# An orientation-pooling and spectral-mixing kernel: neighbour sums on GpSimd, weight setup ahead of the tiles, border additions on VectorE, fewer dummy matmuls

## The chip, the cores and the metric

One Trainium2 chip, all 8 cores; each core computes one image of the batch with the same program. The metric is the device time of one execution, in microseconds (us), of the slowest core.

## The reference

The input is `x`, 8 images of 64x64 pixels and 16 channels. Two stages follow each other. What matters of the first one, which the change touches:

```
h     = relu(conv3x3(x, w3) + b3)                  # 8 hidden channels
theta = pi * sigmoid(conv1x1(h, w1) + b1)          # one angle a pixel
pool(vx, vy) = mean over t = -4..4 of x, sampled bilinearly at (y + t*vy, x + t*vx), clamped at the border
r     = relu([pool(cos, sin), pool(-sin, cos)] @ wr + br)      # 32 -> 8 channels
w     = sigmoid(r @ we + be)                       # 8 -> 2 x 16
out   = (w[:16] + w[16:]) * x
```

The second stage is a layer norm, a 2D Fourier transform over 64x64, a gelu of a 64x64 matrix on real and imaginary parts, the inverse transform, a residual, a second layer norm and a depthwise 3x3 convolution between two projections. Its weights `te`, `fc`, `b1`, `b2`, `fe` are combined with each other on the chip before they are used; here that is called the setup.

## The kernel before, in words

Pooling is linear, so the kernel first projects `x` by `wr` to 8 channels (`projected`, the tile `projp`, line 531 evicts it) and pools those. 128 partitions hold two directions times 64 rows, the free axis 64 pixels times 8 channels (512). A sample at (a, b) pixels from the centre, with its three mirror images, is one **tile** of the list `TILES`: 19 of them, tile 0 = (0, 1), tile 1 = (1, 1), tile 2 = (0, 2), then the rest. `near_sum[n]` and `near_diff[n]` are sums and differences of `projp` shifted by n pixels to either side: n = 1 by VectorE out of PSUM (lines 684 and 692, the last pixel by ScalarE), n = 2, 3, 4 by GpSimd (`neighbours`, lines 443 and 444). TensorE turns them into tiles with 64x64 matmuls, two for the tangent half (`from_tangent`, the upper row group of the array) and two for the normal half (`from_normal`, the other row group). The loop over `TILES` on TensorE issues the tangent half of tile s and then the normal half of tile s - 1, so the two run side by side in what the text calls a **slot**. `TURNED_BANKS` says which PSUM bank a tile goes to; before a bank is written again, TensorE waits until the earlier tile has left it. The first `KEPT` = 12 tiles are copied to SBUF by ScalarE (`keep`, line 531), the others are read from PSUM. VectorE multiplies every tile with a weight (line 772, 20 products, in the order of `PRODUCTS`), the weights being made before from hat functions of the angle (lines 695 to 758). TensorE then adds the products in PSUM (`folded`, 20 matmuls of 128x64 by 512, two run side by side). All matmuls have the line number 855.

Pixels near the left and right border are dealt with apart, on small tiles: `ends_ps` on TensorE, `side_v` on VectorE (line 691), a long chain on GpSimd (lines 454 to 505) with `side_far` and a relu of ScalarE in its middle, border values that went out to DRAM and back (`border`), the products `side_m` (line 494), their additions `side_r` and `ends` (lines 498 to 505, semaphore `side_done`), and at last ten matmuls into the same sum. The eviction to `part` (semaphore `sums_ps`) closes this stage.

Between the folds TensorE also does the setup (three small matmuls into `setup_ps`, read by ScalarE at lines 593 to 595: `hb1`, `mix`, `hb2`), the gate bias (four matmuls of 64x64 by 512 with the constant `be`) and `dc`, a matmul on `hb1`. `keep_clock(n)` issues n matmuls of 128x128 zeros into a bank that nobody reads; each matmul shows as two instructions, since an f32 matmul makes two passes. Each engine runs its own list in the order written. The DMA queue of SyncE (SP) is one list as well: `win` in two halves, `place`, `turn`, two small writes of zeros, `late` (all the weights of the setup and later), `masks`, `img`, `spec`.

## Time and profile before

| what | value |
|---|---|
| median of 3 runs | 93.8 us (93.79 to 94.01) |
| the profiled execution, its own time | 93.7 us |
| its span, slowest core (core 2) | 91.9 us |
| spans of the 8 cores | 91.1 to 91.9 us |
| TensorE busy | 84.3 us of the span, 92% |
| VectorE, ScalarE, GpSimd busy | 45.2, 36.6, 32.3 us |
| end chain, share of the span | TensorE 81%, VectorE 10%, ScalarE 4% |

The span runs from the first to the last instruction of a core, the execution's time has 1.8 us more around it. Rows of the trace have the start in us from the span's start, the time in us, the engine (PE = TensorE, PEld its weight loads, DVE = VectorE, ACT = ScalarE, POOL = GpSimd, SPq = the queue of SyncE), the line of the kernel, the operation, output and inputs with their sizes, and the number of instructions merged; in brackets the engine's idle time before it and what ended it. All rows are of core 2.

### The profile page before, as it was taken

To read this page: it belongs to the slowest core of one execution; us is meant where nothing else is said; L and a number is where in the kernel's file an instruction comes from. 1 tells how busy PE (TensorE), PEld (TensorE's weight loads), DVE (VectorE), ACT (ScalarE), POOL (GpSimd) and SP (SyncE) were. 2 spreads that over 40 slices of the span, in tenths; PEclk is the share of its full clock that TensorE was granted. 3 is DMA by queue.
4 is the path that set the end of the run, shared out by engine and by line. 5 is a ranking of instruction groups with operands and counts; after the bars stand their busy time and mean duration, and the time that the engine had idled before them with its cause. 6 is when DMAs were issued, how large, how long until landed. Compare 5 with 4: busy or idle time off the path is not lost.

```text
span 91.9 us, 2149 instructions; the slowest of 8 cores (91.1 to 91.9 us)
## 1 busy us (share of the span) xinstructions
PE 84.3 (92%) x900; PEld 56.3 (61%) x900; DVE 45.2 (49%) x114; ACT 36.6 (40%) x77; POOL 32.3 (35%) x58
## 2 busy tenths in 40 slices
PE   5998999999999999999999789968999999799950
PEld 5965893555335423434587678953899899756510
DVE  0000879799949999100014757552083764640320
ACT  4102045776779200201137445455713733532130
POOL 7400029979991789988820500000000000000000
PEclk9999999999999999999999999999999999999999
DMA  2979930050000000000000000000000000000022
GB/s 40 231 162 325 241 139 6 2 71 22 4 0 7 0 0 7 0 4 0 4 0 0 0 7 0 0 0 0 7 0 0 7 0 0 7 0 0 0 57 57
DMA packets 2286, 3.23 MB, mean 35 GB/s; under 512 B 1040, under 2 KB 1424, under 8 KB 2276
## 3 DMA queue, kind: packets, MB, share of 16 engines
q1 hardware_dynamic: 2132, 3.00, 13.4%
q8 instruction: 7, 0.11, 0.5%
q10 hardware_dynamic: 144, 0.09, 0.4%
q14 instruction: 3, 0.02, 0.1%
HBM read 2.81 MB, written 0.28 MB: 34 GB/s over the span
## 4 chain that ended last, share of the span: by engine, by line
PE 81%; DVE 10%; ACT 4%; issue 2%; ACTq 0%
PE bank L855 80%; DVE st L805 1%; DVE near_sum L684 1%; DVE x L786 1%; DVE st L789 1%; PE bank L1046 1%; DVE kept L815 1%; ACT projp L531 1%; ACT prod L531 1%; ACT prod L608 1%; DVE near_diff L692 1%; DVE tab L688 1%; ACT st L619 1%; ACT hid L539 1%; DVE st L811 1%
## 5 line engine op out<-in xcount | busy, mean ns | idle before, releaser
L855 PE MATMUL bank<-clock_zeros 128*128 128x128 f32 x124 | 19.5, 309 | 1.0 <-DVE clock_zeros L657 1.0
L855 PEld LDWEIGHTS bank<-clock_zeros 128*128 128x128 f32 x124 | 17.0, 214 | 2.5 <-issue 1.2
L855 PE MATMUL bank<-near_sum,turn_c 64*64 64x512 f32 x60 | 17.3, 593 | 0.2 <-DVE near_diff L692 0.2
L855 PE MATMUL bank<-near_diff,turn_c 64*64 64x512 f32 x60 | 17.4, 593 | 0.0
L855 PEld LDWEIGHTS bank<-near_sum,turn_c 64*64 64x64 f32 x60 | 6.5, 132 | 7.6 <-issue 4.7
L855 PE MATMUL bank<-prod,place_c 128*64 128x512 f32 x40 | 9.5, 602 | 0.0
L531 ACT ACTIVATE kept<-bank 128x512 f32<-128x512 f32 x12 | 7.2, 597 | 3.3 <-PE bank L855 3.3
L855 PE MATMUL bank<-projp,turn_c 64*64 64x512 f32 x16 | 8.2, 602 | 0.0
L855 PE MATMUL bank<-near_sum,place_c 64*64 64x512 f32 x16 | 8.1, 598 | 0.0
L772 DVE TENSOR_TENSOR prod<-kept,bank 128x512 f32<-128x512 f32 x12 | 7.8, 681 | 0.0
L531 ACT ACTIVATE prod<-bank 128x256 f32<-128x256 f32 (+1 forms) x10 | 4.3, 429 | 7.8 <-PE bank L855 6.9
L443 POOL TENSOR_TENSOR near_sum<-projp 128x512 f32<-128x512 f32 x3 | 3.8, 1272 | 10.0 <-ACT projp L531 10.0
L855 PE MATMUL bank<-spec_c,prod 128*64 128x64 f32 (+1 forms) x224 | 7.1, 221 | 0.2 <-DVE prod L371 0.2
L855 PEld LDWEIGHTS bank<-spec_c,prod 128*64 128x64 f32 (+1 forms) x224 | 6.6, 129 | 0.4 <-ACT prod L531 0.3
L855 PEld LDWEIGHTS bank<-near_diff,turn_c 64*64 64x64 f32 x60 | 6.5, 132 | 0.0
L855 PE MATMUL bank<-zT,cw 112*128 112x256 f32 (+1 forms) x18 | 5.7, 459 | 0.1
L855 PEld LDWEIGHTS bank<-prod,place_c 128*64 128x64 f32 x40 | 2.5, 136 | 5.2 <-issue 4.5
L777 DVE TENSOR_SCALAR rT<-bank,late_w 128x128 f32<-128x128 f32 x1 | 0.4, 351 | 9.7 <-PE bank L855 9.7
L855 PEld LDWEIGHTS bank<-zT,cw 112*128 112x128 f32 x18 | 3.2, 189 | 2.6 <-issue 2.4
L382 DVE COPY prod<-bank 64x256 f32<-64x256 f32 x6 | 2.5, 422 | 4.3 <-PE bank L855 4.2
L855 PEld LDWEIGHTS bank<-late_w,prod 128*128 128x128 f32 x32 | 3.6, 192 | 0.8 <-ACT prod L630 0.8
L772 DVE TENSOR_TENSOR prod<-bank,weights 128x512 f32<-128x512 f32 x6 | 4.1, 686 | 0.0
(168 smaller groups left out, 135.7 us busy)
## 6 DMA issues: line engine op xcount, KB each, us to landing
late_w<-in_late SPq DMA_DIRECT2D x1, 968.0 KB, 6.2
spec_c<-in_spec SPq DMA_DIRECT2D x1, 416.0 KB, 8.4
win<-in_win SPq DMA_DIRECT2D x2, 198.0 KB, 3.4
turn_c<-in_turn SPq DMA_DIRECT2D x1, 256.0 KB, 5.8
img<-in_img SPq DMA_DIRECT2D x1, 256.0 KB, 7.9
out<-prod SPq DMA_DIRECT2D x2, 128.0 KB, 2.3
border<-border_scratch SPq DMA_DIRECT2D x2, 72.0 KB, 3.2
front_w<-in_front ACTq DMA_DIRECT2D x1, 89.0 KB, 3.3
```

The lines of the kernel that those rows point to most:

```text
L382: return copy(dst, Z_ps[q][64 * kxh:64 * kxh + 64, :].rearrange("p (n r c i) -> p n r c i", n=8, r=2, i=2)[:, :, ri])
L443: pl.tensor_tensor(near_sum[:, n - 1, :], shifted(n), shifted(-n), ALU.add).then_inc(S("far_added"), 1)
L531: copy = lambda dst, src, **kw: act.activation(dst, src, ACT.Copy, **kw)
L539: act.activation(hid[:, :, :].rearrange("p j y -> p (j y)"), conv_ps, ACT.Relu, bias=K("b3")).then_inc(S("hid_sb"), 1)
L608: act.activation(tg[:, 32 * h:32 * h + 32, :, :].rearrange("p x s c -> p (x s c)"), gate_ps[h][:, :], ACT.Tanh, scale=0.5).then_inc(S("tg_ ...
L619: act.activation(st[:, 4, :], st[:, 3, :], ACT.Abs_reciprocal_sqrt).then_inc(S(f"ln{i}_root"), 1)
L684: v.scalar_tensor_tensor(out=near_sum[:, 0, inner], in0=proj_ps[:, KR:], scalar=1.0 / LENGTH, in1=shifted(-1)[:, inner], op0=ALU.mult, op1 ...
L688: v.tensor_tensor(tab[:, :, :, :], line.unsqueeze(2).to_broadcast([P, 2, T, W]), K("taps").unsqueeze(1).unsqueeze(3).to_broadcast([P, 2, T ...
L692: v.scalar_tensor_tensor(out=near_diff[:, 0, inner], in0=proj_ps[:, KR:], scalar=1.0 / LENGTH, in1=shifted(-1)[:, inner], op0=ALU.mult, op ...
L772: v.tensor_tensor(pixels(prod[:, 1 + s, :]), pixels(turned), by_channel(weight), ALU.mult).then_inc(S("prod_made"), 1)
L786: v.scalar_tensor_tensor(out=x2[:, half, :], in0=sq[:, half, :], scalar=0.5, in1=img[:, half, :], op0=ALU.mult, op1=ALU.mult).then_inc(S(" ...
L855: mm = lambda o, l, rhs, start=True, stop=True: pe.matmul(o, l, rhs, start=start, stop=stop, skip_group_check=True)
```

## The change

1. The six dummy matmuls of `KEEP_PROJ` go, and `KEEP_TURN` falls from 3 to 1. The projection is then one run.
2. `near_sum[1]` (index 0) is made by GpSimd, ahead of `neighbours(2)`; the VectorE instruction and one copy of ScalarE go. On VectorE `near_diff[1]` stands ahead of the `side_v` clamp. Tiles 1 and 2 trade places, so the order is (0, 1), (0, 2), (1, 1).
3. The setup's three matmuls move from behind ten folds to ahead of the tiles (bank 5 in place of bank 2), with their three ScalarE evictions. The load of `late` is issued ahead of the writes of zeros; `masks` has its own semaphore. `dc` and the gate bias stay behind folds, `dc` now behind 14, the gate bias behind it. The matmuls `ends_ps` move into the tile loop, between slot 1 and slot 2.
4. The banks of the tiles are dealt anew: bank 0 joins the rotation, four banks in place of three for most of it.
5. The additions behind `side_m` move from GpSimd to VectorE, behind all 20 products. ScalarE makes one of the nine `side_far` pieces after the last kept tile on its own, the others in the same order as before.

```diff
@@ -46,8 +46,10 @@
...
 TILES = [(a, b) for n in range(1, T + 1) for a, b in [(AXIS, n), (n, n)] + [q for m in range(1, n) for q in ((n, m), (m, n))] if (a, b) != (T, T)]
-TURNED_BANKS = [7, 4, 5, 6, 0, 7, 5, 6, 0, 7, 5, 6, 7, 5, 6, 1, 2, 7, 5]
+TILES[1], TILES[2] = TILES[2], TILES[1]
+TURNED_BANKS = [7, 4, 0, 5, 6, 7, 0, 5, 6, 7, 0, 5, 6, 7, 5, 1, 2, 6, 7]
 KEPT = 12
+SIDE_FROM = 11
...
@@ -55,7 +57,7 @@
...
 KEEP_Z = 5
-KEEP_START, KEEP_PROJ, KEEP_TURN, KEEP_NEAR, KEEP_PART, KEEP_NORM = 10, 3, 3, 1, (2, 1), ((8, 6, 8), (4, 2, 6))
+KEEP_START, KEEP_TURN, KEEP_NEAR, KEEP_PART, KEEP_NORM = 10, 1, 1, (2, 1), ((8, 6, 8), (4, 2, 6))
...
@@ -329,7 +331,7 @@
...
         conv_ps, z_ps, ends_ps, proj_ps = bank[5][:, 0:4 * W], bank[5][:, 4 * W:5 * W], bank[5][:, 5 * W:5 * W + 2 * DEPTH], bank[6]
-        turned_ps, setup_ps = [bank[i] for i in TURNED_BANKS], bank[2]
+        turned_ps, setup_ps, dc_ps = [bank[i] for i in TURNED_BANKS], bank[5], bank[2][:, 0:2 * HID]
...
@@ -390,12 +392,12 @@
...
             sp.dma_start(turn_sb[:, :], turn_in).then_inc(S("turn_loaded"), 16)
+            sp.dma_start(late_sb[:, :], late_in).then_inc(S("late_loaded"), 16)
             for d in range(2):
...
                 sp.dma_start(pads, zeros_in[d]).then_inc(S("pads_out"), 16)
-            sp.dma_start(late_sb[:, :], late_in).then_inc(S("late_loaded"), 16)
-            sp.dma_start(masks_sb[:, :], masks_in).then_inc(S("late_loaded"), 16)
+            sp.dma_start(masks_sb[:, :], masks_in).then_inc(S("masks_loaded"), 16)
             sp.dma_start(img[:, :, :].rearrange("p x c -> p (x c)"), img_in).then_inc(S("img_loaded"), 16)
...
@@ -444,6 +446,7 @@
...
             pl.wait_ge(S("proj_sb"), 1)
+            pl.tensor_tensor(near_sum[:, 0, :], shifted(1), shifted(-1), ALU.add).then_inc(S("next_added"), 1)
             neighbours(2)
...
@@ -494,20 +497,11 @@
...
                                        border[:, q, :].rearrange("p (j k) -> p j k", k=KR).unsqueeze(2).to_broadcast([P, ND, DEPTH, KR]), ALU.mult)
-            step(ins)
-            step(pl.tensor_tensor(side_r[:, :, :, :], side_m[:, 0:2, :, :], side_m[:, 2:4, :, :], ALU.add))
-            for n in (4, 2, 1):
-                step(pl.tensor_tensor(side_r[:, :, 0:n, :], side_r[:, :, 0:n, :], side_r[:, :, n:2 * n, :], ALU.add))
-            pl.tensor_tensor(side_r[:, 0, 0, :], side_r[:, 0, 0, :], side_r[:, 0, ND - 1, :], ALU.add).then_inc(S("side_done"), 1)
-            for h in range(2):
-                rows, at = slice(64 * h, 64 * h + 64), (0, 64 - DEPTH)[h]
-                pl.wait_ge(S("side_done"), h + 1)
-                pl.tensor_tensor(ends[rows, :, at:at + DEPTH].rearrange("p k s -> p s k"), side_r[rows, 1, 0, :].rearrange("p (s k) -> p s k", k=KR),
-                                 side_r[rows, 1, ND - 1, :].rearrange("p (s k) -> p s k", k=KR), ALU.add).then_inc(S("side_done"), 1)
-
+            ins.then_inc(S("side_m_made"), 1)
             pl.wait_ge(S("side_done"), 3)
-            pl.wait_ge(S("late_loaded"), 32)
+            pl.wait_ge(S("late_loaded"), 16)
+            pl.wait_ge(S("masks_loaded"), 16)
             step(pl.tensor_tensor(feg[:, :], K("fe"), K("g2").to_broadcast([P, HID]), ALU.mult))
...
@@ -544,12 +538,16 @@
...
-            pad_sum, pad_diff = near_sum[:, 0, (W - 1) * KR:], near_diff[:, 0, (W - 1) * KR:]
+            pad_diff = near_diff[:, 0, (W - 1) * KR:]
             act.wait_ge(S("proj_sb"), 1)
-            copy(pad_sum, shifted(-1)[:, (W - 1) * KR:])
             copy(pad_diff, shifted(-1)[:, (W - 1) * KR:], scale=-1.0).then_inc(S("near_pads"), 1)
...
             act.activation(line, turn[:, :, :], ACT.Abs).then_inc(S("line_made"), 1)
+            act.wait_ge(S("late_loaded"), 16)
+            act.wait_ge(S("setup_ps"), 1)
+            act.activation(hb1[:, :], setup_ps[0:HID, 64:64 + P], ACT.Identity, bias=K("b_te")).then_inc(S("hb1_sb"), 1)
+            act.activation(mix[:, :], setup_ps[:, 0:2 * HID], ACT.Copy, scale=K("g1")).then_inc(S("mix_sb"), 1)
+            copy(hb2[:, :], setup_ps[:, 192:192 + HID]).then_inc(S("hb2_sb"), 1)
...
@@ -582,20 +580,19 @@
...
                 keep(s)
-            act.wait_ge(S("side_t_made"), 1)
-            side_far(-T, T + 1)
-            act.wait_ge(S("side_far"), 1)
+                if s == SIDE_FROM:
+                    act.wait_ge(S("side_t_made"), 1)
+                if s >= SIDE_FROM:
+                    side_far(s - SIDE_FROM - T, s - SIDE_FROM - T + 1)
+            side_far(KEPT - SIDE_FROM - T, T + 1)
+            act.wait_ge(S("side_far"), 1 + KEPT - SIDE_FROM)
             flat = side_h[:, :, :].rearrange("p j n -> p (j n)")
...
-            act.wait_ge(S("late_loaded"), 32)
-            act.wait_ge(S("setup_ps"), 1)
-            act.activation(hb1[:, :], setup_ps[0:HID, 64:64 + P], ACT.Identity, bias=K("b_te")).then_inc(S("hb1_sb"), 1)
-            act.activation(mix[:, :], setup_ps[:, 0:2 * HID], ACT.Copy, scale=K("g1")).then_inc(S("mix_sb"), 1)
-            copy(hb2[:, :], setup_ps[:, 192:192 + HID]).then_inc(S("hb2_sb"), 1)
+            act.wait_ge(S("masks_loaded"), 16)
             act.wait_ge(S("dc_ps"), 1)
             act.wait_ge(S("dcrow_clear"), 1)
-            act.activation(dcrow[:, 0:2 * HID], setup_ps[:, 256:256 + 2 * HID], ACT.Copy, scale=K("dc_mask")[:, 0:1]).then_inc(S("dcrow_sb"), 1)
+            act.activation(dcrow[:, 0:2 * HID], dc_ps, ACT.Copy, scale=K("dc_mask")[:, 0:1]).then_inc(S("dcrow_sb"), 1)
...
@@ -681,15 +678,14 @@
...
             v.wait_ge(S("proj_sb"), 1)
-            v.scalar_tensor_tensor(out=near_sum[:, 0, inner], in0=proj_ps[:, KR:], scalar=1.0 / LENGTH, in1=shifted(-1)[:, inner], op0=ALU.mult, op1=ALU.add).then_inc(S("near_made"), 1)
             v.wait_ge(S("turn_made"), 1)
...
                             K("taps").unsqueeze(1).unsqueeze(3).to_broadcast([P, 2, T, W]), ALU.mult).then_inc(S("tab_made"), 1)
+            v.scalar_tensor_tensor(out=near_diff[:, 0, inner], in0=proj_ps[:, KR:], scalar=1.0 / LENGTH, in1=shifted(-1)[:, inner], op0=ALU.mult, op1=ALU.subtract).then_inc(S("near_made"), 1)
             v.wait_ge(S("ends_ps"), 1)
             v.tensor_scalar(side_v[:, :, 1, :], ends_ps.rearrange("p (i s) -> p i s", i=2), 1.0, -1.0, ALU.min, ALU.max).then_inc(S("side_v_made"), 1)
-            v.scalar_tensor_tensor(out=near_diff[:, 0, inner], in0=proj_ps[:, KR:], scalar=1.0 / LENGTH, in1=shifted(-1)[:, inner], op0=ALU.mult, op1=ALU.subtract).then_inc(S("near_made"), 1)
...
@@ -771,8 +767,18 @@
...
-
-            v.wait_ge(S("late_loaded"), 32)
+            v.wait_ge(S("ends_clear"), 1)
+            v.wait_ge(S("side_m_made"), 1)
+            step(v.tensor_tensor(side_r[:, :, :, :], side_m[:, 0:2, :, :], side_m[:, 2:4, :, :], ALU.add))
+            for n in (4, 2, 1):
+                step(v.tensor_tensor(side_r[:, :, 0:n, :], side_r[:, :, 0:n, :], side_r[:, :, n:2 * n, :], ALU.add))
+            v.tensor_tensor(side_r[:, 0, 0, :], side_r[:, 0, 0, :], side_r[:, 0, ND - 1, :], ALU.add).then_inc(S("side_done"), 1)
+            for h in range(2):
+                rows, at = slice(64 * h, 64 * h + 64), (0, 64 - DEPTH)[h]
+                v.tensor_tensor(ends[rows, :, at:at + DEPTH].rearrange("p k s -> p s k"), side_r[rows, 1, 0, :].rearrange("p (s k) -> p s k", k=KR),
+                                side_r[rows, 1, ND - 1, :].rearrange("p (s k) -> p s k", k=KR), ALU.add).then_inc(S("side_done"), 1)
+
+            v.wait_ge(S("late_loaded"), 16)
             v.wait_ge(S("rT_ps"), 1)
...
@@ -889,19 +895,27 @@
...
-            keep_clock(KEEP_PROJ, bank[7])
-            projected(PROJ_FIRST, NW // 2)
-            keep_clock(KEEP_PROJ, bank[7])
-            projected(NW // 2, NW).then_inc(S("proj_ps"), 1)
+            projected(PROJ_FIRST, NW).then_inc(S("proj_ps"), 1)
...
             keep_clock(KEEP_TURN, bank[7])
+            pe.wait_ge(S("late_loaded"), 16)
+            pe.wait_ge(S("tanh_sb"), 1)
+            mm(setup_ps[:, 0:2 * HID], K("te_t"), K("fc"))
+            mm(setup_ps[0:HID, 64:64 + P], K("te"), K("b1").to_broadcast([C, P]))
+            mm(setup_ps[:, 192:192 + HID], K("b2").to_broadcast([C, P]), K("fe16")).then_inc(S("setup_ps"), 1)
             pe.wait_ge(S("place_loaded"), 16)
-            pe.wait_ge(S("turn_made"), 1)
-            for i in range(2):
-                for rows, y in ((lower, 0), (upper, H - DEPTH)):
-                    ins = mm(ends_ps[rows, DEPTH * i:DEPTH * i + DEPTH], turn[rows, i, :], fold[rows, y:y + DEPTH])
-            ins.then_inc(S("ends_ps"), 1)
+
+            def border_ends():
+
+                pe.wait_ge(S("turn_made"), 1)
+                for made in ("mix_sb", "hb1_sb", "hb2_sb"):
+                    pe.wait_ge(S(made), 1)
+                for i in range(2):
+                    for rows, y in ((lower, 0), (upper, H - DEPTH)):
+                        ins = mm(ends_ps[rows, DEPTH * i:DEPTH * i + DEPTH], turn[rows, i, :], fold[rows, y:y + DEPTH])
+                ins.then_inc(S("ends_ps"), 1)
+
             sums, differences = (K(n).rearrange("p (n y) -> p n y", n=T) for n in ("sums", "differences"))
...
@@ -943,10 +957,14 @@
...
             pe.wait_ge(S("turn_loaded"), 16)
-            pe.wait_ge(S("near_pads"), 1)
             for s, (a, b) in enumerate(TILES):
-                if max(a, b) == 1:
-                    pe.wait_ge(S("near_made"), 1 + (a != AXIS))
+                if s == 2:
+                    border_ends()
+                if max(a, b) == 1 and a == AXIS:
+                    pe.wait_ge(S("next_added"), 1)
+                elif max(a, b) == 1:
+                    pe.wait_ge(S("near_pads"), 1)
+                    pe.wait_ge(S("near_made"), 1)
                 else:
...
@@ -957,7 +975,7 @@
...
                 elif turned_ps[s] is proj_ps:
-                    pe.wait_ge(S("near_made"), 2)
+                    pe.wait_ge(S("near_made"), 1)
                 elif turned_ps[s] is bank[1]:
...
@@ -968,19 +986,15 @@
...
             pe.wait_ge(S("kept_sb"), KEPT)
-            folded(10)
+            folded(14)
             pe.wait_ge(S("prod_made"), 2 + PRODUCTS.index(16))
-            pe.wait_ge(S("late_loaded"), 32)
-            mm(setup_ps[:, 0:2 * HID], K("te_t"), K("fc"))
-            mm(setup_ps[0:HID, 64:64 + P], K("te"), K("b1").to_broadcast([C, P]))
-            mm(setup_ps[:, 192:192 + HID], K("b2").to_broadcast([C, P]), K("fe16")).then_inc(S("setup_ps"), 1)
+            pe.wait_ge(S("hb1_sb"), 1)
+            mm(dc_ps, hb1[:, :], K("fc")[0:HID, :]).then_inc(S("dc_ps"), 1)
+            pe.wait_ge(S("prod_made"), 2 + PRODUCTS.index(17))
+            pe.wait_ge(S("masks_loaded"), 16)
             for cols in (lower, upper):
...
                     mm(gate_ps[h][cols, :], K("half_of")[rows, cols], K("be")[rows, :], True, False)
-            folded(4)
-            pe.wait_ge(S("hb1_sb"), 1)
-            pe.wait_ge(S("hb2_sb"), 1)
-            mm(setup_ps[:, 256:256 + 2 * HID], hb1[:, :], K("fc")[0:HID, :]).then_inc(S("dc_ps"), 1)
             folded(len(TILES) - 1 - folds)
...
             for k in range(KR):
```

## Rows read from the trace of the kernel before

**Rows 1.** The chain that ended last (start us, us, what), two pieces before the products
```profile
12.63 0.61 ACT projp L531
...
15.39 33.96 PE bank L855 x254
```

**Rows 2.** Timeline of TensorE up to the first tile
```profile
1.04 4.63 PE L855 MATMUL bank<-clock_zeros 128*128 128x128 f32 x20 [1.04 <-DVE clock_zeros L657]
...
8.85 0.94 PE L855 MATMUL bank<-clock_zeros 128*128 128x128 f32 x6
9.72 0.89 PE L855 MATMUL bank<-front_w,win 96*64 96x32 f32 x24
10.54 0.94 PE L855 MATMUL bank<-clock_zeros 128*128 128x128 f32 x6
11.40 1.12 PE L855 MATMUL bank<-front_w,win 96*64 96x32 f32 x32
12.46 0.94 PE L855 MATMUL bank<-clock_zeros 128*128 128x128 f32 x6
13.32 0.40 PE L855 MATMUL bank<-place_c,turn 64*64 64x5 f32 x8
13.65 0.49 PE L855 MATMUL bank<-clock_zeros 128*128 128x128 f32 x2
14.09 0.62 PE L855 MATMUL bank<-near_sum,place_c 64*64 64x512 f32 x1
```

**Rows 3.** Timelines of VectorE and GpSimd between the angle and the hats
```profile
12.60 0.29 DVE L680 SCALAR_TENSOR_TENSOR turn<-bank,v 128x128 f32<-128x128 f32 x1
...
15.96 1.16 DVE L700 TENSOR_SCALAR hats<-bank 128x512 f32<-128x512 f32 x2
...
18.37 0.23 DVE L730 SCALAR_TENSOR_TENSOR bank<-bank,hat_own 128x64 f32<-128x64 f32 x1 [0.47 <-ACT kept L531]
...
13.31 1.27 POOL L443 TENSOR_TENSOR near_sum<-projp 128x512 f32<-128x512 f32 x1 [10.01 <-ACT projp L531]
```

**Rows 4.** SP's issues of zeros and late weights; landings (KB, us) of two loads
```profile
2.56 1.42 SPq L396 DMA_DIRECT2D border_scratch<-in_zeros  x2
4.02 0.39 SPq L397 DMA_DIRECT2D late_w<-in_late  x1
...
late_w<-in_late SPq DMA_DIRECT2D x1, 968.0 KB, 6.2
spec_c<-in_spec SPq DMA_DIRECT2D x1, 416.0 KB, 8.4
```

**Rows 5.** Timelines in the tile stream: two evictions six slots apart, first bank wait
```profile
19.37 0.60 ACT L531 ACTIVATE kept<-bank 128x512 f32<-128x512 f32 x1 [0.26 <-PE bank L855]
...
24.52 0.60 ACT L531 ACTIVATE kept<-bank 128x512 f32<-128x512 f32 x1 [0.26 <-PE bank L855]
...
25.26 0.61 PE L855 MATMUL bank<-near_sum,place_c 64*64 64x512 f32 x1
```

**Rows 6.** Timeline of TensorE behind the tiles
```profile
32.75 4.51 PE L855 MATMUL bank<-prod,place_c 128*64 128x512 f32 x20
37.19 1.10 PE L855 MATMUL bank<-late_w 64*128 64x64 f32 x6
38.22 1.09 PE L855 MATMUL bank<-late_w,masks 64*64 64x512 f32 x8
...
43.23 1.09 PE L855 MATMUL bank<-place_c,ends 128*64 128x64 f32 x16
```

**Rows 7.** Timelines of GpSimd and VectorE: border additions, last products
```profile
37.85 1.71 POOL L498 TENSOR_TENSOR side_r<-side_m 128x720 f32<-128x720 f32 x1
...
41.95 0.62 POOL L505 TENSOR_TENSOR ends<-side_r 64x40 f32<-64x40 f32 x2
...
35.30 1.88 DVE L772 TENSOR_TENSOR prod<-kept,bank 128x512 f32<-128x512 f32 x3
```

**Rows 8.** Windows: length, busy us of PE, PEld, DVE, ACT, POOL, granted clock, DMA
```profile
60.31:62.37 2.06, 1.06 (x8) 0.89 (x9) 1.21 (x3) 1.18 (x3) 0.00 (x0) 1.00 0.00 0
```

## The prediction, made before the changed kernel was run

> **What bounds the kernel now.** I read the chain of waits first, then TensorE's timeline along it, then the other engines only where that timeline has a hole. The chain goes through the eviction of the projection and then stays on TensorE from 15.39 for 33.96 us without a break [rows 1]. In this stretch nobody is worth speeding up but TensorE: a matmul taken out of it is time gained, a wait elsewhere is worth nothing. Ahead of it the chain is: hidden layer, projection on TensorE, eviction, near sum, line, near difference, first full slot. Two of the pieces there are dummies: 6 instructions from 8.85 to 9.72 and 6 from 10.54 to 11.40, both ahead of the end of the projection at 12.46 [rows 2]. VectorE makes the angle meanwhile and is ready at 12.89 [rows 3], so angle and projection end nearly together.
>
> The slot is the unit of the tile stream: evictions six slots apart start at 19.37 and 24.52 [rows 5], 5.15 / 6 = 0.858 us a slot. From the first full slot (15.39) to the folds (32.75, rows 6) stand 19 slots, 16.30 us, in 17.36: 1.06 are lost, some 0.4 because the normal halves run behind the tangent halves, the rest to banks. The first bank wait is tile 12, which waits for the eviction of tile 9: that ends at 25.12 and the tile starts at 25.26 [rows 5], where eleven slots behind 15.39 would have been 24.83. Two more such waits follow; together I put them at 0.65.
>
> **The change part by part, on core 2.**
>
> Dummies of the projection: 0.87 + 0.86 = 1.73 leave. The projection itself takes 0.82 + 1.06 = 1.88 and so ends at 8.85 + 1.88 = 10.73, the eviction runs from 10.90 to 11.50 in place of 12.63 to 13.23 [rows 1, 2].
>
> Near sum on GpSimd: an op of the same size takes 1.27 and starts 0.08 behind the eviction, the next start is 1.23 later [rows 3], the first of six such ops. So near_sum 1 is there at 11.58 + 1.27 = 12.85 and tile 0 starts at about 12.9, where it started at 14.09 [rows 2]. near_sum 2, which tile 1 needs in its new place, is there at 14.08; slot 1 starts at 14.13. On VectorE's side the line follows the angle: 12.89, line and products with the taps to 13.9, near_diff 1 at 14.5. It is needed only in slot 2, so the trade of tiles hides it. Slot 1 starts 15.39 - 14.13 = 1.26 earlier; this is less than 1.73 as GpSimd's second op is late next. The chain of GpSimd gets one op longer but starts 1.73 earlier, so n = 3 and 4 come 0.5 earlier than before and are never waited for.
>
> Setup ahead of the tiles: one dummy (0.29) and three matmuls, 1.03 from 37.19 to 38.22 [rows 6], from 10.73 to 12.05. They fit ahead of 12.9: cost nothing, with 0.85 to spare. Cover gone: if `late` came later than 11.9 the tiles would move. It was issued at 4.02 and landed 6.2 later, at 10.2 [rows 4]; issued at 2.56, in the place of the writes of zeros, I take it between 8.8 and 10.2, and as the bound above 12.4, from the old issue with the 8.4 of the slowest load [rows 4]: the setup would end at 13.4, tile 0 start at 13.5 and slot 1 at 14.4, 0.3 later. The load also stands nearer behind `win`, which the first matmuls wait for; I take nothing, bounded by 0.8 to both sides, the distance between the cores' spans (91.1 to 91.9), as the page doesn't show when `win` landed. The three evictions (0.8 us of ScalarE) lie between line (13.2) and the taps (13.9), and cost 0.1.
>
> ends_ps in the stream: 8 instructions, 0.33 from 13.32 to 13.65 [rows 2], now behind slot 1: +0.33, all of it on the path. Behind it on VectorE wait the clamp and everything for the weights: the hats start at about 16.3 in place of 15.96, later by 0.35. VectorE idles 0.47 at 18.37 for the second kept tile [rows 3], which covers this; the products start as before and, no longer waiting for tile 12, end at about 35.8 in place of 37.18 [rows 7].
>
> Banks: tiles 3 to 13 go four banks round. The evictions of tiles 1 to 5 will come late, back to back at 0.6 from about 17.7, since ScalarE's taps 3 and 4 still wait for the hats; they have caught up by tile 6 and tile 6 needs bank 0 (tile 2) at 18.85, when it is just free. I take 0.1 lost in place of 0.65.
>
> So slot 1 at 14.13, 16.30 for 19 slots, 0.33 for ends_ps, 0.4 for the skew, 0.1 for banks: the folds start at 31.3 in place of 32.75, **1.45 earlier**.
>
> Behind the tiles: setup leaves, 1.03 and the 0.14 of waiting ahead of it (ten folds end at 32.75 + 10 x 0.43 = 37.05, the setup starts at 37.19). dc stays, the gate bias stays with its 1.09 [rows 6]. The folds stay 20 at 0.43. **1.17 less.** The border matmuls then come at 43.23 - 1.45 - 1.17 = 40.6.
>
> Border additions on VectorE: on GpSimd they run from 37.85 to 42.57 [rows 7], so if they stayed they would now be late: their start moves up with the last kept tile, by about 1.3, to 36.5, and their end would be 41.2. On VectorE three products of 512 elements take 1.88, 0.6 from start to start and 0.68 each [rows 7], so 720 take 0.9, 320, 160, 80 and 40 about 0.5, 0.3, 0.25 and 0.2, the two last 0.35: 2.5. VectorE is free at 35.8, starts at 36.5, ends at 39.0, 1.6 ahead of need. It costs nothing; should GpSimd's chain not move at all, it ends at 40.3 and still is not late. GpSimd's own last work, for weights needed past 62, ends earlier than now.
>
> All that follows `sums_ps` is unchanged and moves as a block. **Sum: 1.45 + 1.17 = 2.6 us.** The profiled execution took 93.7 us (span 91.9 and 1.8 around it), so 91.1; the median, 93.8, stands 0.1 above it, so I expect 91.1 to 91.2 and say 91.1.
>
> **The clock.** From 12.05 to 12.9 and at 13.9 TensorE will now stand idle, and real work fills some 1 of the 2.1 us ahead of slot 1. The nearest row: from 60.31 to 62.37 TensorE was busy for 1.06 of 2.06 us, granted 1.00, the higher of its levels (2.4 GHz) [rows 8], and the matmuls behind it ran at full pace. So I take no cost. The Trainium skill (TensorE: Matmul & The Clock Gate, "A second HAM failure mode: psum-queue depth-cycling") warns that frequent short idles between groups of matmuls can make the clock fall and rise again; by that rule taking out dummies is the danger here, and the time would be that of the last rival, 93.4 or more, in place of 91.1.
>
> **The rivals.**
>
> Evictions late: ScalarE has the setup's evictions and taps ahead of the kept tiles. If they are half a us later than I have them, the four banks don't help: 0.55 of the bank gain goes and 0.5 more, 92.2. For it: the eviction of tile 2 is just in time. Against: ScalarE idles 0.26 in each slot [rows 5] and catches up.
>
> Start tied elsewhere: the change doesn't do what it says, the tiles start no earlier, as the angle (12.89) sets the start and not the projection. Then only the 1.17 behind the tiles is left: 92.5. Against: tile 0 needs nothing of the angle.
>
> `late` late: 0.3 lost, 91.4.
>
> The clock falls (slower than before): the first 20 dummies took 4.63 us, 0.232 each, against 0.145 for those at 8.85 [rows 2]; I read this as the slow level, though the record of the granted clock doesn't show it. At half the pace a slot takes 1.7. A stretch of 4.6 us costs 2.3: 93.4, hardly a gain. The point where it decides is 2.6 us lost, 5.2 us at half pace, three slots at 1.7. Two such stretches cost 4.6: 95.7. The slowest of eight cores counts, so one core is enough.
>
> **How the numbers follow.** Forecast 0.64, with a range of its own from 90.4 to 91.9 (no skew and no bank wait, 0.7 together; to the other side `late`, `win` and half a us in the stream). Evictions 0.16, start tied 0.04, `late` 0.05, clock 0.11, of which over half ends slower. What a measurement of this kernel can tell from no change is about 0.3%, 0.28 us. Faster by more 0.90, within 0.04, slower 0.06. The range reaches from 90.3 to 92.6 and leaves out the clock and the ends of the others.
>
> **What would show it.** Right: projection evicted at 10.9, tile 0 at 12.9, slot 1 at 14.1, the folds' first matmul near 31.3, twenty-eight fold instructions in one row, setup's matmuls ahead of 12.1, the border additions on VectorE in 2.5 us with their end ahead of TensorE's arrival at 40.6. Wrong: fold start past 32, a hole on TensorE ahead of the border matmuls, tile matmuls more than 0.45 apart in the same quarter, a first matmul moved by `win`, or the block behind `sums_ps` longer than before.

## The result, and the profile of the kernel after

The kernel after takes 94.97 us (median of 20 runs, 93.91 to 95.88) where the kernel before takes 93.86 (20 runs, 93.59 to 94.01): ratio 1.0051, 95% interval 1.0028 to 1.0074. It is slower, and the forecast of 91.1 missed by 3.9 us. (Ratios leave out the executions of a kernel that are more than 1.5% above its fastest or in which one die is slower at a lower clock, so for a kernel that loses more of the clock in some executions than in others the ratio stands lower than the medians say, here 1.0051 against 1.012.) Its executions form two groups of ten, 93.91 to 94.63 us and 95.31 to 95.88, and the median lies in the gap between them.

The first view is that of the cores: span and mean granted clock of TensorE (die 0 is cores 0 to 3). Here are the best and the slowest core.

```profile
core 1: 90.9 us, clock 0.981
...
core 4: 93.7 us, clock 0.942
...
die 0 (median of its cores): 92.1 us, clock 0.960
die 1 (median of its cores): 92.1 us, clock 0.963
```

In the profiled execution of the kernel before no core was below 0.99. Here none is above 0.981, in any of the 20 executions (160 core spans). The two groups differ in the slowest core: in each execution of the longer group some core has 0.940 to 0.942, as core 4 here, and in the shorter group none is below 0.954. The page of core 4 says where, in 40 slices of 2.34 us:

```profile
PE   5998599999999999999999789968999999899960
PEld 5958463636554542332676778964699899755510
...
PEclk9999855559999999999999999999999999999998
```

The clock falls once, in the fifth slice, stays at half for four, comes back and holds to the end. The row of TensorE's busy share has a dent in the same slice. Windows of core 4 (length, busy us of PE, PEld, DVE, ACT, POOL, granted clock, DMA share, GB/s):

```profile
10.00:11.00 1.00, 0.14 (x2) 0.00 (x0) 0.90 (x4) 0.64 (x2) 0.49 (x1) 1.00 1.01 312
11.00:12.00 1.00, 0.78 (x3) 0.66 (x4) 0.90 (x4) 0.00 (x0) 1.00 (x2) 0.53 0.57 205
...
18.00:20.00 2.00, 2.00 (x13) 0.93 (x10) 1.85 (x7) 0.84 (x3) 1.30 (x5) 0.50 0.00 0
20.00:22.00 2.00, 2.00 (x17) 0.83 (x10) 1.90 (x10) 1.25 (x3) 1.91 (x3) 0.67 0.00 0
```

0.50 is the lower of the two levels, 1.2 GHz in place of 2.4. It lasts from 11 to about 21.3 us. The timeline of TensorE on core 4 answers to [rows 2]:

```profile
7.92 1.80 PE L861 MATMUL bank<-front_w,win 96*64 96x32 f32 x56
9.65 0.49 PE L861 MATMUL bank<-clock_zeros 128*128 128x128 f32 x2
11.22 1.80 PE L861 MATMUL bank<-late_w 64*128 64x64 f32 x6 [1.08 <-DMA late_w<-in_late]
12.95 0.80 PE L861 MATMUL bank<-clock_zeros 128*128 128x128 f32 x2
13.68 1.11 PE L861 MATMUL bank<-near_sum,place_c 64*64 64x512 f32 x1
...
17.14 0.55 PE L861 MATMUL bank<-place_c,turn 64*64 64x5 f32 x5
```

The projection is done at 9.72, three groups of dummies are one, and the setup stands 1.08 us before `late` is there. From then on everything takes longer, up to twice as long: the setup's six instructions 1.80 in place of 1.10 [rows 6], a tile's matmul 1.11 in place of 0.62 [rows 2]. The chain of waits of core 4 answers to [rows 1]:

```profile
2.57 8.61 DMA late_w<-in_late
11.18 0.04 issue
11.22 39.88 PE bank L861 x263
```

It no longer goes through the projection at all: the transfer of `late` sets the start. It was issued 1.45 us earlier than in the kernel before [rows 4], but took 8.61 us in place of 6.1 on this core, so it landed 1.1 us later. Four of the eight cores (0, 3, 4, 5) waited for it, 0.84 to 1.25 us. Not every fall begins with this wait: core 2 had no wait for it, and its first tile's matmul takes 1.08 us as well.

The parts that were meant to be shorter are shorter. Behind the tiles, core 1, answering to [rows 6]:

```profile
32.92 6.23 PE L861 MATMUL bank<-prod,place_c 128*64 128x512 f32 x28
...
39.44 1.09 PE L861 MATMUL bank<-late_w,masks 64*64 64x512 f32 x8
...
42.23 1.09 PE L861 MATMUL bank<-place_c,ends 128*64 128x64 f32 x16
```

From the first fold to the border matmuls 9.31 us, before 10.48: 1.17 less, as summed. And the border additions on VectorE, core 4, answering to [rows 7]:

```profile
40.81 0.91 DVE L772 TENSOR_TENSOR side_r<-side_m 128x720 f32<-128x720 f32 x1 [0.92 <-POOL side_m L497]
41.76 1.13 DVE L774 TENSOR_TENSOR side_r<-side_r 128x320 f32<-128x320 f32 x3
42.92 0.20 DVE L775 TENSOR_TENSOR side_r<-side_r 128x40 f32<-128x40 f32 x1
43.04 0.47 DVE L778 TENSOR_TENSOR ends<-side_r 64x40 f32<-64x40 f32 x2
```

2.7 us from 40.81 to 43.51 (predicted 2.5), and TensorE needs them at 44.99. So the parts behind the tiles do what they should; what went wrong lies between 9.7 and 21.3 us.

### The profile page after: what moved, and what is told of

Same layout as the page of the kernel before. It is cut to its first block, busy times and chain, and to the rows that moved or that the text cites. A ratio compares the mean times of both kernels' runs of the same rounds, so it can differ in the third digit from the quotient of the medians.

```text
span 93.7 us, 2121 instructions; the slowest of 8 cores (90.9 to 93.7 us)
## 1 busy us (share of the span) xinstructions
PE 85.0 (91%) x884; PEld 56.4 (60%) x884; DVE 47.2 (50%) x120; ACT 36.6 (39%) x76; POOL 29.2 (31%) x52
## 4 chain that ended last, share of the span: by engine, by line
PE 74%; DMA 9%; DVE 7%; ACT 3%; SPq 2%; issue 2%
PE bank L861 73%; DMA late_w<-in_late 9%; DVE st L811 1%; DVE x L792 1%; DVE st L795 1%; PE bank L1060 1%; DVE kept L821 1%; ACT prod L525 1%; ACT prod L605 1%; ACT st L616 1%; DVE st L819 1%; DVE st L818 1%; DVE st L814 1%; DVE st L817 1%; ACT prod L642 1%
## 5 line engine op out<-in xcount | busy, mean ns | idle before, releaser
L861 PE MATMUL bank<-near_diff,turn_c 64*64 64x512 f32 x60 | 18.0, 642 | 0.0
L861 PE MATMUL bank<-near_sum,turn_c 64*64 64x512 f32 x60 | 18.0, 642 | 0.0
L861 PE MATMUL bank<-clock_zeros 128*128 128x128 f32 x108 | 16.8, 307 | 1.0 <-DVE clock_zeros L654 1.0
L861 PEld LDWEIGHTS bank<-clock_zeros 128*128 128x128 f32 x108 | 14.7, 213 | 2.5 <-issue 1.2
L861 PE MATMUL bank<-near_sum,place_c 64*64 64x512 f32 x16 | 10.0, 832 | 0.0
L861 PE MATMUL bank<-projp,turn_c 64*64 64x512 f32 x16 | 9.9, 833 | 0.0
L861 PEld LDWEIGHTS bank<-near_sum,turn_c 64*64 64x64 f32 x60 | 7.1, 143 | 3.8 <-issue 2.1
L861 PEld LDWEIGHTS bank<-near_diff,turn_c 64*64 64x64 f32 x60 | 7.0, 143 | 3.9 <-issue 3.7
L491 POOL TENSOR_TENSOR side_w<-side_h,side_e 128x864 f32<-128x864 f32 x1 | 2.0, 2026 | 6.2 <-ACT side_h L590 6.2
```

What stands on the lines that cost most here:

```text
L491: step(pl.tensor_tensor(side_rows, side_h[:, :, :], side_e[:, :, :, :].rearrange("p q s t -> p (q s t)").unsqueeze(1).to_broadcast([P, ND, ...
L861: mm = lambda o, l, rhs, start=True, stop=True: pe.matmul(o, l, rhs, start=start, stop=stop, skip_group_check=True)
```

## The experiments

All are timed against the kernel before on the same chip. "The clock is lost" below means a mean granted clock of 0.981 or less for a core's whole span; for the kernel before that was 2 of 456 core spans in these comparisons. Unless it is said otherwise an edit is made to the kernel after.

**1. Fill the holes.** Five more dummies: three behind the projection, one ahead of tile 0, one between tiles 0 and 1.

```diff
-KEEP_START, KEEP_TURN, KEEP_NEAR, ... = 10, 1, 1, ...
+KEEP_START, KEEP_TURN, KEEP_NEAR, ... = 10, 4, 2, ...
                 from_tangent(s)
+                if s == 0:
+                    keep_clock(1, bank[0])
```

> The changed kernel with five dummy matmuls put back where TensorE waits anyway: three more behind the projection, one more ahead of the first tile, one between tiles 0 and 1. Theory A (the change's 2.6 us are there, the clock eats them: TensorE had too little to do between the projection and the tiles): granted clock 0.99 or more on all cores, time 91.0 to 91.8 us. Rival B (the clock falls because of something else, such as the denser stream of real matmuls): clock stays at 0.94 to 0.98 and the time at 94 to 95.5. Rival C (the clock is mended, but the late weights hold the setup on some cores): clock 1.00, 92 to 92.6.

Measured: 93.25 us (7 runs), ratio 0.9944 (0.9923 to 0.9965); clock lost on 6 of 56 core spans in place of all. Dummies alone, which add work, take 1.7 us off. But the spans of the cores that keep the clock are 90.1 to 91.4, not the 89.3 that the forecast needs. The timeline of core 1 shows a second loss:

```profile
16.53 1.28 POOL L446 TENSOR_TENSOR near_diff<-projp 128x512 f32<-128x512 f32 x1
16.68 1.19 DVE L692 TENSOR_SCALAR hat_own<-tab 128x64 f32<-128x64 f32 x1
17.95 1.15 DVE L696 TENSOR_SCALAR hats<-bank 128x512 f32<-128x512 f32 x2
...
18.68 0.77 ACT L560 ACTIVATE bank<-tab,place_c 128x256 f32<-128x256 f32 x2 [1.94 <-DVE hats L696]
...
19.39 2.04 ACT L525 ACTIVATE kept<-bank 128x512 f32<-128x512 f32 x4
...
20.59 0.61 PE L861 MATMUL bank<-near_sum,place_c 64*64 64x512 f32 x1 [0.61 <-ACT kept L525]
```

TensorE stands 0.61 us before tile 6 until ScalarE has evicted tile 2 (0.60 to 0.61 on four cores, 0.17 and 0.18 on two, nothing on the other two). Read upwards: the evictions run back to back (four in 2.04 us) behind the taps at 18.68, these behind the hats at 17.95, these behind `hat_own`, which takes 1.19 us for 64 elements (0.28 to 0.30 on all cores before) and starts late itself, as VectorE first waits for `ends_ps`. That is the rival "evictions late".

**2. The kernel before without the six dummies of the projection**, the part of the change that I had priced as pure gain.

```diff
-KEEP_START, KEEP_PROJ, KEEP_TURN, ... = 10, 3, 3, ...
+KEEP_START, KEEP_PROJ, KEEP_TURN, ... = 10, 0, 3, ...
```

> The kernel before without its six dummies of KEEP_PROJ, nothing else changed. Theory A: if these dummies hold the clock up, it falls here as well, granted 0.94 to 0.98, and the time is 94 to 96 us. Rival D (the clock fell in the changed kernel because of the wait for the late weights or the split start of the tiles, not for these six dummies): clock 0.99 or more, and 93.8 less what the earlier projection gives, near sum waits for the angle then, so 93.2 to 93.6.

Measured: 96.46 us (5 runs), ratio 1.0284 (1.0260 to 1.0308), clock lost on 40 of 40 core spans. Nothing else is changed and no transfer is late. Windows of its slowest core:

```profile
12.00:13.00 1.00, 0.00 (x0) 0.00 (x0) 0.90 (x4) 0.00 (x0) 1.00 (x2) 1.00 0.33 112
13.00:14.00 1.00, 0.74 (x10) 0.64 (x10) 1.00 (x4) 0.28 (x1) 1.00 (x1) 0.98 0.06 19
14.00:15.00 1.00, 1.00 (x5) 0.29 (x4) 1.00 (x3) 0.48 (x1) 1.00 (x2) 0.50 0.08 9
```

TensorE idles for 1.60 us until the angle is there, and the clock is down when the tiles begin. The six dummies take 1.7 us of TensorE ahead of the tiles, and without them the kernel is 2.6 us slower.

**3. The kernel after with the six dummies put back** (and two more behind the projection).

> The changed kernel with the six dummies of KEEP_PROJ back inside the projection and KEEP_TURN at 3, as before. Theory A: clock 0.99 or more; the projection ends 1.7 us later, the setup and tiles with it, so 92.6 to 93.2 us (1.17 us less behind the tiles, 0.3 to 0.5 for the banks, little at the start). Rival B: clock still 0.94 to 0.98 and 94 us or more.

Measured: 93.83 us (12 runs), ratio 0.9998 (0.9982 to 1.0014), clock lost on 4 of 96 core spans. The clock is mended (the four core spans are all of one execution), but the expectation of 92.6 to 93.2 was too low. Tile 0 starts at 13.75 to 14.90 on seven cores of the profiled execution (the eighth has a span of 100.7 us and is left out), before at 13.28 to 14.09, so the start is no earlier and on some cores later. From there to the folds it takes 19.15 us in place of 18.66, as `hat_own` and with it the evictions come late. That takes 0.5 of the 1.17 us behind the tiles, the later start takes the rest.

**4. The load of `late` issued in its old place**, behind the writes of zeros.

> The changed kernel with the late weights issued behind the writes of zeros, as before. If the early issue of the late weights took time from the other loads, the wait of TensorE for them ends at the same time or earlier than in the changed kernel (10.2 to 11.5 us into the span) and the time is equal, 94 to 95.5 us. If the early issue was of use, it ends 0.5 to 1 us later, the clock falls earlier or longer, and the time is 95 to 96.5.

Measured: 95.72 us (6 runs), ratio 1.0123 (1.0052 to 1.0194), clock lost everywhere. The median is in the range expected should the early issue be of use, but the later landing that was to bring it does not show. The six times lie in or near the two groups of the kernel after, two at 94.3 to 94.6 and four at 95.6 to 96.1, and the two ratio intervals overlap. In the profiled executions the load lands at 10.2 to 11.7 us here and at 10.5 to 11.6 in the kernel after: the earlier issue brought no earlier landing, and whether it is worth anything stays open.

**5 and 6. Two ways to mend the hats**, both on top of experiment 1: VectorE makes the along hats and `hat_own` ahead of its wait for `ends_ps`; or ScalarE makes `hat_own` (sign turned, and the scalar 2.0 that uses it made -2.0).

```diff
-            v.wait_ge(S("ends_ps"), 1)
-            v.tensor_scalar(side_v[...], ends_ps..., 1.0, -1.0, ALU.min, ALU.max).then_inc(S("side_v_made"), 1)
...
             v.tensor_scalar(hat_own[:, :], tab[:, 1, 0, :], 1.0, 1.0, ALU.min, ALU.subtract).then_inc(S("own_hats_made"), 1)
+            v.wait_ge(S("ends_ps"), 1)
+            v.tensor_scalar(side_v[...], ends_ps..., 1.0, -1.0, ALU.min, ALU.max).then_inc(S("side_v_made"), 1)
```

> The kernel with the five dummies put back, and on VectorE the clamp side_v (which waits for the matmuls ends_ps) moved behind hat_along and hat_own. Theory A (the wait of VectorE for ends_ps, idle 1.9 us on core 3, makes hats, ScalarE's taps and evictions late, and TensorE waits 0.8 to 1.2 us for the eviction of tile 2 ahead of tile 6): the hats come 0.6 to 1.2 us earlier, the hole ahead of tile 6 shrinks to 0.3 or less, the time falls from 93.25 to about 92.4 to 92.8. Rival B (the evictions are late for another reason): the hole stays, 93.1 to 93.4.

> Dummies put back, and hat_own made by ScalarE with a relu (its sign turned in the product) in place of VectorE. On core 3 that VectorE instruction took 0.76 us in place of 0.28 before and ended just when a sum of GpSimd had ended. Theory A (VectorE waits for GpSimd's running instruction in this one): the hats start 0.5 to 1.0 us earlier, the hole ahead of tile 6 shrinks by as much, 92.5 to 92.9 us. Rival B (its length was a result of something else, or the next VectorE instruction waits in its place): time 93.1 to 93.4 and the next instruction is the long one.

Measured: 93.39 us median with a ratio of 0.9803 (0.9782 to 0.9823), and 92.10 with 0.9802 (0.9789 to 0.9814), 6 runs each; clock lost on 7 and on 5 of 48 core spans. Where all cores keep the clock both take 91.9 to 92.2, 1.2 us less than experiment 1 and less than either expectation. The traces agree: where the clock holds it is 18.82 us from tile 0 to the folds on every core with either mend, and up to 19.94 in experiment 1, and TensorE no longer stands before tile 6. So the late evictions cost about 1.2 us, and either mend alone removes them. That the medians differ is due to the clock.

**7. The border ends one slot sooner**, ahead of slot 1, with four and two dummies and none between the tiles.

```diff
-                if s == 2:
+                if s == 1:
                     border_ends()
```

> Dummies put back but without the one between tiles 0 and 1, and the matmuls ends_ps there in its place, ahead of slot 1. Theory A: ends_ps come some 1.3 us earlier, the clamp no longer waits, 0.33 us leave the tile stream and the hole ahead of tile 6 closes: 92.0 to 92.5 us, clock 0.99 or more. Rival B (the setup's evictions, for which ends_ps waits, are late there): slot 1 starts later and 93 or more. Rival C: clock falls without that dummy, 94 or more.

Measured: 91.17 us in the profiled run, spans 89.0 to 89.4 with clocks of 0.991 to 1.00: the number of the forecast, but with an edit that the change does not have. The folds start at 31.38 on its slowest core; the forecast had 31.3. From tile 0 to the folds it is 18.26 us (18.36 on one core), 0.4 less than before the change. But the other five runs took 92.7 to 94.9, with clock lost on one or two cores each (6 of 48 core spans), median 93.91.

**8. Fewer dummies still** (three and one, with the mends of 6 and 7).

> ends_ps ahead of slot 1, hat_own on ScalarE, and only two of the four taken dummies put back (KEEP_TURN 3, KEEP_NEAR 1). Theory A (all losses are those three: clock, ends_ps, the long VectorE instruction; the dummies between projection and tiles cost up to 0.6 us where the late weights hold the setup): 91.4 to 92.0 us if the clock holds. Rival C (two dummies are too few): clock 0.96 to 0.98 on some cores and 93 or more.

Measured: 94.36 us (6 runs), ratio 1.0035 (1.0015 to 1.0054). Cores that keep the clock have spans of 88.0 to 89.5, the shortest of all; 16 of 48 lose it and have 90.8 to 92.7. The time is that of the slowest of eight.

**9 to 12. More dummies**, border ends ahead of slot 1: six and two, seven and three, six and two with the border additions back on GpSimd (all with `hat_own` on ScalarE), and six and two with `hat_own` on VectorE.

> The kernel after with KEEP_TURN 6 and KEEP_NEAR 2 (six more dummies; they fill the time in which TensorE waits for late), the border ends behind the first tile, and hat_own on ScalarE. Theory (clock, then late evictions): the earlier runs without a dummy between the tiles lost the clock on a core whose transfer of late was late; six dummies behind the projection cover that wait up to about 11.3 us, so the clock holds at 0.98 or more on all cores in nearly all executions, spans 89.0 to 90.0, time 91.0 to 91.8, ratio to the kernel before 0.970 to 0.978. Rival (the clock needs the dummy between the tiles, or falls by chance): cores at 0.96 in half of the executions, median 92.5 to 94.5.

> The same with KEEP_TURN 7 and KEEP_NEAR 3. Theory: the clock holds everywhere, and where late has landed by 10.9 us the eighth and ninth dummy cost 0.06 us each, so 91.1 to 91.9, within 0.3 us of the one with six and two. Rival (six and two still lose the clock now and then): this one's median is 0.5 us or more under the other's. Third (the dummies delay the setup and so the start): 0.3 us or more above the other's.

> The one with six and two, and the eight border additions back on GpSimd, as in the kernel before. The prediction: on GpSimd they end about 4.1 us behind the product of the borders, some 41.9 us less what the earlier start of the borders gives, while the folds need them at about 40.6: 0 to 0.7 us slower than the one with six and two. Rival (the additions on VectorE hold up the products of the last tiles, or contend with GpSimd): the same or up to 0.5 us faster.

> The one with six and two, but hat_own on VectorE as in the kernel after. Theory (GpSimd's running operation holds the VectorE instruction): hat_own takes 0.7 to 1.1 us in the trace in place of 0.28, and tile 6 waits for its bank on some cores; with the border ends moved ahead the hats start 0.5 us sooner, so the wait is at most 0.6 us: 0 to 0.6 us slower than the one with six and two. Rival (it costs nothing once the border ends are ahead): within 0.2 us.

| dummies | other edit | median us (runs) | ratio (95%) | core spans with the clock lost |
|---|---|---|---|---|
| 6 and 2 | | 92.40 (6) | 0.981 (0.977 to 0.985) | 4 of 48 |
| 7 and 3 | | 92.38 (4) | 0.9839 (0.9820 to 0.9857) | 0 of 32 |
| 6 and 2 | additions on GpSimd | 92.64 (6) | 0.9864 (0.9831 to 0.9897) | 2 of 48 |
| 6 and 2 | `hat_own` on VectorE | 91.98 (5) | 0.9784 (0.9761 to 0.9807) | 1 of 40 |

With six and two I expected the clock to hold on all cores in nearly all executions, and 4 of 48 core spans lost it, in three of six executions; in the profiled run these are cores 1 and 6, the only two of the eight that waited for `late` (0.23 and 0.79 us). But in the run with the additions on GpSimd three cores waited 0.19 to 0.41 us and none fell, so the wait does not decide it; that it makes a fall likelier is suggested by these few and not shown. Seven and three hold everywhere, at no gain in the median over six and two: the additional dummies cost what the falls did.

The additions: with them on GpSimd TensorE waits for them on all eight cores, 0.38 to 0.41 us; on core 2 the timelines of GpSimd and TensorE show

```profile
40.88 0.62 POOL L508 TENSOR_TENSOR ends<-side_r 64x40 f32<-64x40 f32 x2
...
41.55 1.15 PE L862 MATMUL bank<-place_c,ends 128*64 128x64 f32 x16 [0.38 <-POOL ends L508]
```

which is 0.4 us where the prediction gave 0.6 to this part (41.2 against a need at 40.6). In the times the difference, 0.2 us, is within the intervals.

`hat_own` on VectorE takes 0.93 to 0.95 us on all eight cores, and still costs nothing once the border ends are one slot sooner: it is 18.26 us from tile 0 to the folds either way. So the rival was right here, and no tile waits for its bank, which the theory had expected on some cores. Timelines of GpSimd and VectorE, core 1:

```profile
15.30 1.27 POOL L445 TENSOR_TENSOR near_sum<-projp 128x512 f32<-128x512 f32 x1
...
15.69 0.94 DVE L692 TENSOR_SCALAR hat_own<-tab 128x64 f32<-128x64 f32 x1
```

**13 to 16. The load of `late` cut in two**, so that the setup waits for its own columns alone.

```diff
-            sp.dma_start(late_sb[:, :], late_in).then_inc(S("late_loaded"), 16)
+            cut = late_at["b_fe"][1]
+            sp.dma_start(late_sb[:, 0:cut], late_in[:, 0:cut]).then_inc(S("late_loaded"), 16)
+            sp.dma_start(late_sb[:, cut:], late_in[:, cut:]).then_inc(S("late_rest"), 16)
```

Whoever reads the other columns (VectorE and GpSimd behind the border, ScalarE ahead of `dcrow`, TensorE ahead of the gate bias) waits for `late_rest` too. First with the dummies of the kernel after, then with four and two, six and two, and seven and three and the border ends ahead of slot 1.

> The kernel after with the transfer of late cut in two: the columns that the setup reads go first, with a semaphore of their own, the rest behind them. The dummies stay one and one. Theory (the missing dummies let the clock fall, the wait for late only makes it worse): no core waits for late any more, yet the granted clock still falls to 0.50 on most cores between 12 and 18 us; as with core 1 of the kernel after, spans of 90.9 to 92.5, time 93.0 to 94.3. Rival (the wait for late is the cause): clocks of 0.99 or more, spans 89 to 90.5, time 91 to 92.3.

> The kernel with KEEP_TURN 4, KEEP_NEAR 2 and the border ends behind the first tile, where 6 of 48 cores had fallen to a clock of 0.98 or less, and late cut in two. If those fell because late came late: clock 0.99 or more on all cores in all executions, spans 88.6 to 89.6, time 90.8 to 91.5. Rival (four and two are too few with or without the wait): a core at 0.98 or less in half of the executions, median over 92.5.

> The one with six and two dummies, the border ends behind the first tile and hat_own on VectorE, and late cut in two. Theory: no core waits for late, so none falls; six dummies last 0.45 us longer than four, spans 89.0 to 90.2, time 91.3 to 92.0 in all executions, ratio to the kernel before 0.973 to 0.980. Rival (the clock of a core falls by chance at this number of dummies): one execution in five at 93.4, as without the cut.

> The same with seven and three: clock 1.00 on all cores in all executions; two or three dummies more than with six and two, 0.1 to 0.5 us slower than that one where its clock holds, 91.6 to 92.4.

| dummies | median us (runs) | ratio (95%) | core spans with the clock lost |
|---|---|---|---|
| 1 and 1, border ends in slot 2 | 93.75 (12) | 0.9990 (0.9978 to 1.0002) | 96 of 96 |
| 4 and 2 | 91.57 (4) | 0.9753 (0.9739 to 0.9767) | 0 of 32 |
| 6 and 2 | 91.93 (6) | 0.9797 (0.9782 to 0.9812) | 1 of 48 |
| 7 and 3 | 92.36 (4) | 0.9842 (0.9827 to 0.9856) | 0 of 32 |

The first line settles the cause. No core waits for `late` any more, and still every core loses the clock in every execution. Timeline of its core 5:

```profile
10.23 1.10 PE L866 MATMUL bank<-late_w 64*128 64x64 f32 x6
11.26 0.49 PE L866 MATMUL bank<-clock_zeros 128*128 128x128 f32 x2
12.08 1.08 PE L866 MATMUL bank<-near_sum,place_c 64*64 64x512 f32 x1 [0.33 <-POOL near_sum L451]
```

Behind the projection there is one idle stretch of 0.33 us, and the first tile's matmul already takes 1.08 in place of 0.62 (so it is on cores 2, 4 and 6 too; on 1, 3 and 7 the fall comes behind the first tile's matmuls, on core 0 already in the projection). So the missing dummies bring the clock down without any wait for `late`: with the wait as it was, experiment 1 puts dummies back and 50 of 56 core spans keep the clock; without it and without them none does. The wait comes on top of that. 94.97 - 93.75 is 1.2 us in the medians, and what it consists of is the longer group: eleven of the twelve executions here take 93.5 to 94.1 with no core below 0.954, and the twelfth, 97.0, is unlike both groups of the kernel after.

The second line is the version with the lowest ratio and median of all, 2.5% faster than the kernel before; the interval of six and two without the cut (experiment 12) overlaps with its own. Its DMA view (KB, us from issue to landing) and the timeline of TensorE on its slowest core, 4:

```profile
late_w<-in_late SPq DMA_DIRECT2D x1, 838.0 KB, 8.2
...
late_w<-in_late SPq DMA_DIRECT2D x1, 130.0 KB, 5.7
```

```profile
9.06 1.81 PE L866 MATMUL bank<-front_w,win 96*64 96x32 f32 x56
10.79 1.16 PE L866 MATMUL bank<-clock_zeros 128*128 128x128 f32 x8
11.88 1.10 PE L866 MATMUL bank<-late_w 64*128 64x64 f32 x6
12.91 0.71 PE L866 MATMUL bank<-clock_zeros 128*128 128x128 f32 x4
13.55 0.64 PE L866 MATMUL bank<-near_sum,place_c 64*64 64x512 f32 x1
...
31.81 6.23 PE L866 MATMUL bank<-prod,place_c 128*64 128x512 f32 x28
...
41.12 1.09 PE L866 MATMUL bank<-place_c,ends 128*64 128x64 f32 x16
```

The setup starts in one row with the projection and its dummies, the tiles without a hole behind it, and from the folds to the border matmuls it is again 9.31 us. 13% of the load are enough for the setup, and they land 5.7 us after their issue (5.1 to 6.7 on the eight cores).

## Why the prediction was wrong

**"So I take no cost" (the clock): the step that failed.** I took the stretch at 60.31 with TensorE half busy and a granted clock of 1.00 [rows 8] as proof that idle time of this size is harmless. The dummies ahead of the tiles were what kept it so here: without those of the projection the kernel before loses the clock in all executions (experiment 2), and the kernel after with one and one loses it whether or not it waits for a load (experiment 13, and the kernel after itself). The rival had the right price (93.4 to 95.7, measured 95.0) and the right mechanism; I gave it 0.11 as one stretch of another place spoke against it. What makes the two stretches differ no run shows, nor whether it is the idle time or the work that the dummies add that counts. The rule of the Trainium skill that I weighed (TensorE: Matmul & The Clock Gate, "A second HAM failure mode: psum-queue depth-cycling") says that frequent short idles between groups of matmuls make the clock go down and up again. The traces agree that it goes down where the dummies leave short idles (0.33 us in experiment 13), though here it falls once and then holds.

**`late` "between 8.8 and 10.2": failed.** It landed 7.9 to 9.1 us after its issue, at 10.5 to 11.6; in the kernel before it was 6.1 to 7.2 us, at 10.1 to 11.2. I had carried over 6.2 from an issue at 4.02 [rows 4], and an issue 1.45 us earlier did not make it land earlier, here or against experiment 4. The DMA engines have nearly no free time until then (the window at 10 to 11 shows a DMA share of 1.01), so I take it that the load ends when what is queued has been moved, wherever it is issued; this is argued and not shown. The bound of 12.4 held. The tiles were to move only if it came later than 11.9, but that was of core 2, where I had the projection end at 10.73; on core 4 it ends at 9.72 and the load comes at 11.18, so TensorE idles 1.08 us there all the same. Forecast at 0.3 us in its rival, it costs 1.2 in the medians.

**"The eviction of tile 2 is just in time", 0.1 us for banks: failed once the clock holds.** It is up to 0.6 us late, because the hats start at 16.7 to 18.0 (experiment 1, cores 3 and 1) and not at 16.3. The text had `ends_ps` 0.35 us later; on core 1 VectorE waits 1.5 us for it. And the sum has no term for `hat_own`, which is held by GpSimd. From tile 0 (12.9) to the folds (31.3) the forecast had 18.4 us; with the clock held and the tile stream as in the change it is 19.15 (experiment 3). The rival (0.16, 92.2) named the place and a price of about 1 us; measured 1.2.

**Start of the tiles: right where nothing else interferes.** On core 1 the eviction of the projection starts at 10.41 and tile 0 at 12.49, 2.08 later; forecast 10.90 to 12.9, 2.0. GpSimd's near sum sets the start, as said.

**Behind the tiles: right,** 1.17 us to the hundredth. **Border additions: right,** 2.7 us for 2.5, done 1.5 us ahead of need; left on GpSimd they are some 0.4 us late.

**The sum.** The 2.6 us are not in the change as it stands: with dummies that mostly hold the clock it takes 93.25 (experiment 1), 0.6 less than before. They can be had with one more edit, the border ends a slot sooner: one execution of experiment 7 took 91.17. That this is the forecast's number is partly luck, as the edit takes out the late evictions that the sum did not have. With the clock held in each of four executions, 91.57 was had, 0.5 above the forecast. The range reached up to 92.6 and left the clock out; that it was the only rival on the other side, with one core enough to decide, should have made me keep it in.

## What to carry to other kernels

A dummy matmul is priced by what happens without it, not by its own length: take out the dummies alone in the old kernel first, as that one run (96.46 us) would have shown the step that failed. A row that shows the clock held in one place was no proof for another. Where a load that a stage needs is large and the stage reads a small part of it, cut the load; a landing time measured at one place in the queue isn't carried to another. When a wait is moved onto VectorE or ScalarE, look what stands behind it in that engine's queue and who frees banks from there.

## What the runs showed of the hardware

**How few dummies decide.** The counts are of kernels that differ a little in other edits too. All cores lose the clock with one and one (304 of 304 core spans, with experiments 4 and 13), 16 of 48 with three and one, 6 of 48 with four and two and a wait for `late`, none of 32 with four and two and no such wait. The last is only four executions, and six and two without the wait still had 1 of 48, so that four and two are always enough is not shown. Which core falls differs from one execution to the next, so a version with a good best time (91.17) can have a poor median (93.91).

**VectorE's `hat_own` waits for GpSimd's running operation.** It takes 0.18 or 0.19 us where it starts just as one of them ends (experiment 14, all cores), and 0.75, 0.94 or 1.19 us where one has just begun or is half done, and then it ends about 0.06 us behind that operation: 16.68 + 1.19 = 17.87 and 16.53 + 1.28 = 17.81 in experiment 1; 15.69 + 0.94 = 16.63 and 15.30 + 1.27 = 16.57 in experiment 12. It is so in the kernel before too, where it starts at 15.58 and ends at 15.86 on core 2 and GpSimd's operation ends at 14.54 + 1.27 = 15.81: its 0.28 us already held a wait. The wait shows as a longer time of the instruction and not as idle time before it. The Trainium skill (SBUF — State Buffer, "Who interferes with whom") says that a VectorE instruction that uses the port pair which it shares with GpSimd gets it for the whole instruction or waits until GpSimd's has ended; the rows agree.
